# Moving the transposes of x from TensorE to VectorE and a DMA through DRAM

### What is the reference?

```python
proj = einsum('bsd,ed->bse', xn, in_proj_w)          # 1024 tokens, 512 -> 8192 + 8192 + 2048 + 128
hBC = silu(causal_conv4(proj_hBC) + conv_b)          # along the tokens, per channel
hs, Bm, Cm = split(hBC)                              # hs: 128 heads of 64 channels, 8 groups
dt = clip(softplus(dt + dt_bias), 0, 100)
xch = (hs * dt[..., None]).reshape(b, nc, 128, H, 64)
Y_diag = einsum('bzlhn,bzshn,bhzls,bzshp->bzlhp', C, B, L, xch)   # sum over the tokens s
Y_off = ...                                          # the same with the state of the chunk before
y = Y_diag + Y_off + hs * D
out = group_rms_norm(y * silu(gate)) * norm_w
result = x + out @ out_proj_w.T + ffn(xn)
```

### What does the change do?

For 124 of the 128 units (all but the last four of the last group) TensorE's four transposes go. VectorE transposes the unit in 32x32 blocks within its quadrants of 32 partitions (`turn`) into `x_blocks`; SyncE stores that to DRAM (`park`, 256 KB) and reads it back with four DMAs of 64 KB, in pieces of 512 B, so that the blocks come to the partitions of their tokens (`load_x`) in `x_rows`; VectorE then multiplies `x_rows` by dt instead of the PSUM bank. `x_blocks` and `x_rows` have one buffer each, the DRAM tensor has four slots of which two are used. `turn` comes 4 quarters ahead of the product, the load waits for the product of the unit before.

```diff
+def by_blocks(g, u):
+    return not (g == G - 1 and u >= ALONE)
...
+        x_blocks = sb("x_blocks", [P, 4, 4, SQ])
+        x_rows = sb("x_rows", [P, 4, 4, SQ])
...
+                def park(g, u):
+                    sp.wait_ge(s_turn, g * UNITS + u + 1)
+                    sp.dma_start(parked[u % 2], x_blocks[:, :, :, :].rearrange("p b c i -> p (b c i)")
+                                 ).then_inc(s_parked, 16)
+                def load_x(g, u):
+                    sp.wait_ge(s_parked, 16 * (g * UNITS + u + 1))
+                    wait(sp, s_xdt, g * UNITS + u)
+                    for b in range(4):
+                        sp.dma_start(x_rows[b * SQ:(b + 1) * SQ, :, :, :].rearrange("k a c i -> k a (c i)"),
+                                     parked[u % 2].rearrange("(a k) (b r) -> b k a r", a=4, b=4)[b]
+                                     ).then_inc(s_rows, 16)
+                def x_tile(a, first):
+                    for late in (0, 1):
+                        x = a - first + late * TILES
+                        if x >= 0 and x % 2 == 0 and x // 2 < J:
+                            return late, x // 2
+                    return None
                 def group(g, late):
                     for a in range(TILES):
...
                         if late or a >= 4:
                             load_tile(g, a)
+                        at = x_tile(a, 8)
+                        if at and (late or not at[0]) and by_blocks(g - at[0], 2 * at[1]):
+                            load_x(g - at[0], 2 * at[1] + 1)
+                        at = x_tile(a, 6)
+                        if at and (late or not at[0]) and by_blocks(g - at[0], 2 * at[1]):
+                            park(g - at[0], 2 * at[1])
+                        at = x_tile(a, 7)
+                        if at and (late or not at[0]) and by_blocks(g - at[0], 2 * at[1]):
+                            park(g - at[0], 2 * at[1] + 1)
+                            load_x(g - at[0], 2 * at[1])
...
                         at = member_at(t, 9, 2)
-                        if at and (late if at[0] else new):
+                        if at and (late if at[0] else new) and not by_blocks(g - at[0], at[1]):
                             transpose_x(g - at[0], at[1])
...
+                def turn(g, u):
+                    j, n = u // 2, u % 2
+                    dve.wait_ge(s_silu, g * CONVS + 4 + u + 1)
+                    wait(dve, s_parked, 16 * (g * UNITS + u))
+                    dve.transpose(x_blocks[:, :, :, :].rearrange("p b c i -> p c b i"),
+                                  x_tokens(j, n * HT, (n + 1) * HT).rearrange("p (c b k) -> p c b k", c=4, b=4)
+                                  ).then_inc(s_turn, 1)
                 def times_dt(g, u):
                     j, n = u // 2, u % 2
-                    dve.wait_ge(s_xt, g * UNITS + u + 1)
                     if u == 0:
                         dve.wait_ge(s_tab, 16 * (g + 1))
-                    dve.tensor_tensor(xdt[:, u % 2, :, :, :],
-                                      ps[:, BANK_X, :].rearrange("p (c e f) -> p c e f", c=4, e=2),
-                                      dt_g[:, 4 * n:4 * n + 4, 2 * j:2 * j + 2].unsqueeze(3)
+                    if by_blocks(g, u):
+                        dve.wait_ge(s_rows, 64 * (g * UNITS + u + 1))
+                        wait(dve, s_y, g * UNITS + u - 1)
+                        to = xdt[:, n, :, :, :].rearrange("p c e (d i) -> p c (e d) i", d=2)
+                        of = x_rows[:, :, :, :].rearrange("p a c i -> p c a i")
+                    else:
+                        dve.wait_ge(s_xt, u - ALONE + 1)
+                        to = xdt[:, n, :, :, :]
+                        of = ps[:, BANK_X, :].rearrange("p (c e f) -> p c e f", c=4, e=2)
+                    dve.tensor_tensor(to, of, dt_g[:, 4 * n:4 * n + 4, 2 * j:2 * j + 2].unsqueeze(3)
                                       .to_broadcast([P, 4, 2, HP]), ALU.mult).then_inc(s_xdt, 1)
...
                         at = member_at(t, 10, 2)
                         if at and (late if at[0] else new):
                             times_dt(g - at[0], at[1])
+                        at = member_at(t, 6, 2)
+                        if at and (late if at[0] else new) and by_blocks(g - at[0], at[1]):
+                            turn(g - at[0], at[1])
```

More of the change, by code:

```diff
@@ L56 @@
 UNITS = 2 * J
+SQ = 32
 EXTRA = 8
@@ L161, in wait, with build @@
         eng.wait_ge(sem, value)
-def build(nc, x, w_in, w_out, w_gate, w_up, w_down, decays, tables, out):
+def build(nc, x, w_in, w_out, w_gate, w_up, w_down, decays, tables, parked, out):
     with ExitStack() as whole:
@@ L191, in build @@
         mixer(nc, ps, xn_hi, xn_lo, acc, mask, ident, ones1, w_raw, w_hi, w_lo, par,
-              s_wraw, s_whi, s_wlo, w_in, w_out, decays, tables, out)
+              s_wraw, s_whi, s_wlo, w_in, w_out, decays, tables, parked, out)
 def prologue(nc, ps, xn_hi, xn_lo, acc, mask, ident, ones1, w_raw, w_hi, w_lo, par,
@@ L696, in mixer @@
 def mixer(nc, ps, xn_hi, xn_lo, acc, mask, ident, ones1, w_raw, w_hi, w_lo, par,
-          s_wraw, s_whi, s_wlo, w_in, w_out, decays, tables, out):
+          s_wraw, s_whi, s_wlo, w_in, w_out, decays, tables, parked, out):
     with ExitStack() as ctx:
@@ L744, in mixer @@
         s_xt = sem("s_xt")
+        s_turn = sem("s_turn")
+        s_parked = sem("s_parked")
+        s_rows = sem("s_rows")
         s_xdt = sem("s_xdt")
@@ L842, in _ @@
                 load_rows(G - 1, 12)
+                load_x(G - 1, ALONE - 1)
                 load_tile(G, 0)
@@ L889, in transpose_x @@
                     pe.wait_ge(s_silu, g * CONVS + 4 + 2 * j + n + 1)
[L890 to L893, removed]
+                    pe.wait_ge(s_g, g * UNITS)
+                    pe.wait_ge(s_xdt, g * UNITS + u)
                     for c in range(4):
@@ L1361 @@
     tables = nc.dram_tensor("tables", (G, P, TOK * HG), F32).ap()
+    parked = nc.dram_tensor("parked", (4, P, HT), F32).ap()
     out = nc.dram_tensor("out", (T, HID), F32, kind="ExternalOutput").ap()
-    build(nc, **args, decays=decays, tables=tables, out=out)
+    build(nc, **args, decays=decays, tables=tables, parked=parked, out=out)
     r = run_bass_kernel_spmd(nc, [arrays], core_ids=[0])
```

### Where does the old version spend its time?

One profiled execution on the slowest core, in us unless ns is written; L12 is line 12 of the kernel. 1 busy time (PEld: TensorE's weight loads), 2 busy tenths in 40 slices (PEclk: granted clock), 3 DMA queues, 4 the chain that ended last, 5 costly groups with the idle time before them and its releaser, 6 DMA issues.

```text
span 1619.2 us, 24905 instructions
## 1 busy us (share of the span) xinstructions
PE 1588.4 (98%) x8436; PEld 1260.1 (78%) x8436; DVE 1220.0 (75%) x1777; ACT 1169.8 (72%) x2876; POOL 1061.9 (66%) x686
## 2 busy tenths in 40 slices
PE   6999999999999999999999999999999999999997
PEld 5678777787777877787777877787777877787776
DVE  7962667776878688777878687777877688777876
ACT  5412598858887588848887688858887688858883
POOL 1900278856877478756877577756876577756875
PEclk9999999999999999999999999999999999999999
DMA  7000232222222323222322233222322222223221
GB/s 281 1 27 33 83 111 93 92 77 60 92 92 79 103 92 93 91 70 64 109 90 80 82 105 99 75 68 95 108 92 78 71 93 92 79 77 99 92 79 66
DMA packets 67759, 140.20 MB, mean 87 GB/s; under 512 B 5456, under 2 KB 7504, under 8 KB 67632
## 3 DMA queue, kind: packets, MB, share of 16 engines
q1 hardware_dynamic: 67632, 138.61, 26.5%
HBM read 134.65 MB, written 3.93 MB: 86 GB/s over the span
## 4 chain that ended last, share of the span: by engine, by line
PE 84%; ACT 2%; DVE 1%; POOL 1%; issue 1%; DMA 0%; DVEq 0%; ACTq 0%
PE ps L862 47%; PE ps L931 7%; PE ps L929 7%; PE ps L930 7%; PE ps L878 7%; PE ps L896 4%; PE ps L882 3%; PE ps L906 1%; ACT dec L1016 1%; PE ps L938 1%; PE ps L907 0%; POOL dec L1259 0%; DMA c_row<-decays 0%; ACT dec L1026 0%; ACT dec L1022 0%
## 5 line engine op out<-in xcount | busy, mean ns | idle before, releaser
L1259 POOL TENSOR_TENSOR dec<-dec,cb 128x768 f32<-128x768 f32 x256 | 490.3, 1916 | 246.8 <-ACT dec L1026 246.3
L1094 DVE SCALAR_TENSOR_TENSOR cv<-ps,par,cv 128x510 f32<-128x510 f32 (+2 forms) x456 | 340.1, 746 | 208.8 <-ACT cv L1000 198.0
L862 PE MATMUL ps<-xn_hi,w_hi 128*128 128x512 f32 x1152 | 329.0, 407 | 2.2 <-PEq L289 1.1
L1016 ACT ACTIVATE dec<-c_row,tok_g 128x128 f32<-128x128 f32 x1024 | 325.2, 392 | 1.7 <-issue 1.4
L862 PE MATMUL ps<-xn_lo,w_hi 128*128 128x512 f32 x1152 | 316.3, 396 | 0.0
L862 PE MATMUL ps<-xn_hi,w_lo 128*128 128x512 f32 x1152 | 316.3, 396 | 0.0
L862 PEld LDWEIGHTS ps<-xn_hi,w_lo 128*128 128x128 f32 x1152 | 217.2, 189 | 53.1
L862 PEld LDWEIGHTS ps<-xn_lo,w_hi 128*128 128x128 f32 x1152 | 216.6, 188 | 52.5
L862 PEld LDWEIGHTS ps<-xn_hi,w_hi 128*128 128x128 f32 x1152 | 204.7, 189 | 40.1 <-POOL w_lo L1249 1.6
L1249 POOL TENSOR_TENSOR w_lo<-w_raw,w_hi 128x512 fp32r<-128x512 f32 x143 | 200.1, 1400 | 27.9 <-ACT w_hi L973 27.9
L1268 POOL TENSOR_TENSOR g_lo<-zs,g_hi 128x512 fp32r<-128x512 f32 x96 | 132.1, 1377 | 130.3 <-ACT g_hi L1037 130.3
(11 more groups left out here) (146 smaller groups left out, 2491.2 us busy)
## 6 DMA issues: line engine op xcount, KB each, us to landing
c_row<-decays SPq DMA_DIRECT2D x128, 512.0 KB, 4.7
w_raw<-w_in SPq DMA_DIRECT2D x146, 260.0 KB, 2.8
wo_raw<-w_out SPq DMA_DIRECT2D x32, 513.0 KB, 3.7
raw_g<-w_gate SPq DMA_DIRECT2D x4, 688.0 KB, 10.8
raw_u<-w_up SPq DMA_DIRECT2D x4, 688.0 KB, 14.7
raw_d<-w_down SPq DMA_DIRECT2D x3, 768.0 KB, 18.2
acc<-x SPq DMA_DIRECT2D x4, 512.0 KB, 5.6
out<-acc SPq DMA_DIRECT2D x8, 256.0 KB, 2.0
```

Source lines behind the costliest of these rows:

```text
L862: mm = pe.matmul(ps[:, t % 3, :], w[:, tile % 2, k, :], v[:, k, n * HT:(n + 1) * HT], start=(w is w_hi and v is xn_hi and k == 0), stop=(w ...
L1016: down = act.activation(dec[:, d, 2 * b + e, 2 * z, :], c_row[:, u % 2, e, c:c + P], ACT.Relu, bias=c_g[:, t, h:h + 1], scale=-1.0)
L1094: tap = dve.scalar_tensor_tensor(out=cur, in0=taps_view(ps[:, t % 3, :], 0, S - d), scalar=par[:, tile, 3 - d:4 - d], in1=cur, op0=ALU.mul ...
L1259: pool.tensor_tensor(v, v, cb[:, 2 * n + b, :, :].rearrange("p c l -> p (c l)") .unsqueeze(1).to_broadcast([P, 2, 3 * P]), ALU.mult).then_ ...
```

### What were the times without the change?

| | before |
|---|---|
| time, median of 3 (lowest to highest) | 1622.02 us (1621.2 to 1622.22) |
| time of the profiled execution | 1620.97 us |
| its span | 1619.2 us |
| PE busy | 1588.4 us, 98% |
| DVE busy | 1220.0 us, 75% |
| ACT busy | 1169.8 us, 72% |
| POOL busy | 1061.9 us, 66% |
| chain that ended last, PE's share | 84% |
| of it the transposes (L896) | 4% |
| DMA queue q1, share of 16 engines | 26.5% |

### Did it help?

| | before | after |
|---|---|---|
| time, median (lowest to highest) | 1621.64 us (1621.2 to 1622.22) | 1779.43 us (1777.68 to 1784.99) |
| time of the profiled execution, its span | 1620.97, 1619.2 us | 1780.67, 1778.9 us |
| PE busy | 1588.4 us, 98% | 1593.4 us, 90% |
| DVE busy | 1220.0 us, 75% | 1381.3 us, 78% |
| ACT, POOL busy | 1169.8, 1061.9 us | 1174.7, 1087.4 us |

The account below looks back on a forecast made before the run. The prediction took TensorE to bound the kernel: 1622 us, less 56 for transposes leaving its queue, plus 14 given back by busy VectorE and ScalarE, makes 1580 us, range 1561 to 1638 us.

Parts of the forecast that it names:

- the 14 that the forecast had allowed: Dense stretches: VectorE and ScalarE have nearly no room, TensorE sometimes waits for a bank freed late; gives back about 14 us.
- TensorE bounds the kernel; 56 us leave its queue.: TensorE, busy all 172.00 us of a one-group stretch, loses four transposes in 124 units, 0.45 us each: 56 us.
- A turn costs 0.69 us like other operations.: VectorE's 124 added block transposes, priced like its other 128x512 operations at 0.69 us: 86 us, 11 us more per group.
- A load must land within 8.88 us and needs 4 to 7; nearly always that is enough.: Trip through DRAM: the 256 KB load needs 4 to 7 us of about two quarters, 8.88 us, so stays off the path.
- The strongest other way, late loads and 1690 us,: Loads queued behind row loads land 2 to 3 us late; VectorE stalls, net 1 us lost per unit; slower: chance 0.18.
- Its half: Half of the late loads' net loss of some 1 us per unit, forecast to give about 1640 us.

### Why was the prediction wrong?

The kernel took 1779.43 us instead of 1621.64, where 1580 us and a gain had been forecast. The main cause is that the loads of x come back late, because they are issued late: with nothing but SyncE's list reordered (the store and load of x ahead of the same tile's row and weight loads, the w_out load one tile later), the kernel took 1658.24 us and VectorE's wait for `x_rows` fell from 157.1 to 12.1 us. That is 121 us of the 199 us between forecast and measurement. The other 78 us are 13 by which taking out all transposing earned less than the 56 us forecast, 23 for the block transposes, 41 for the product out of SBUF and 15 unexplained, less the 14 that the forecast had allowed.

The runs by what they change (the one without any transposing was measured once; before took 1620.6 to 1621.6 us in every series):

| step | time us | difference |
|---|---|---|
| before | 1621.6 | |
| without any transposing | 1579.2 | -42 |
| that with the turns alone added | 1601.8 | +23 to 1579.2 |
| that with the product out of SBUF alone added | 1620.2 | +41 to 1579.2 |
| the full change with the reordered queue | 1658.2 | +15 to 1579.2 + 23 + 41 |
| the change as made | 1779.4 | +121 to 1658.2 |

- **"TensorE bounds the kernel; 56 us leave its queue."** The mechanism held, the size was too large. Without any transposing the kernel gained 42 us. TensorE's busy time fell by 51.5 us, 0.42 us a unit where 0.45 was taken, and TensorE stood idle 9.7 us more; its share of the chain that ended last fell from 84% to 52%, so other engines set the pace before all was earned.
- **"A turn costs 0.69 us like other operations."** Right: 0.70 us. But the turns alone, added to the kernel without any transposing, cost it 23 us, and the forecast had 14 us for all that is given back.
- **The product was not priced at all.** The sum had it unchanged, although the diff moves its operand from PSUM to SBUF. It went from 683 to 1294 ns (1495 with the reordered queue), and alone that cost 41 us, as much as the matmuls' removal earned. With both operands in SBUF it stands still until the GpSimd operation it began in has ended: 2.35 us beside GpSimd's 2.10 us operation, 0.69 us with GpSimd idle, and all 67 products of the changed kernel that took over 0.9 us ended 0.54 to 0.55 us after such an operation. Out of PSUM, in the kernel with the turns alone, 112 of 128 began inside a GpSimd operation and none took over 0.70 us. The Trainium skill, page "SBUF — State Buffer", section "SBUF: two separate sides", says that VectorE with two SBUF inputs and a GpSimd operation that reads SBUF take one port pair in turn, for whole instructions. The trace agrees, by the 67 products just named. By that rule the diff alone foretold the slower product.
- **"A load must land within 8.88 us and needs 4 to 7; nearly always that is enough."** This is the step that failed. The durations were right: 3.0 us for the store, and from the first issue of a load's four pieces to the last landing 5.2 us on average in even units and 3.6 in odd ones (4.0 and 3.8 with SyncE's list reordered). The start was wrong. It was taken as the moment when the data and the buffer are ready, but SyncE issues in order, and the store of the odd unit and the load of the even one stood behind a weight load or w_out load that waits for `w_lo` or `wo_lo`: 271 of the 319 us that passed, over 62 odd units, from the end of the block transposes to the issue of the store. One example: ready at 914.74 us, issued at 924.19 and 924.72, landed for a product at 931.07. On average an even unit's load landed 13.5 us after the product before, against the 8.88 us of the forecast; with the list reordered it was 7.0 us.
- **The strongest other way, late loads and 1690 us,** had the right symptom (2.8 us in each of 57 waits) and the wrong place: not behind row loads in the DMA, but behind a semaphore wait in the issuing queue. Its half is also 1628 us and not 1640, if its 1690 is 1566 + 124. And it was too small. The trace suggests why beside the slow product: a late load feeds back. One standstill of VectorE holds up the gated y, so ScalarE's `g_hi` (its wait for VectorE's zs went from 18.1 to 214.5 us), GpSimd's `g_lo` and the `w_lo` behind it, and that is what SyncE waits for before it issues the next load. The order of this loop is read from the trace; it was not broken at another point than SyncE's list.

What stays open: the last 15 us between the two VectorE costs added up and the full change with the reordered queue. 12.1 us of waiting for odd units' loads are in it, and the two costs on VectorE need not add up. The kernel with both and no trip took 1679.2 us, measured once, and doesn't settle it: it has a wait of its own, worth 11.8 us of VectorE's standing still, and VectorE is busy 25.6 us longer in it than in the full kernel with the reordered list. The reorder moved two things, the pair of store and load and the w_out load, and what each is worth wasn't told apart.

### What carries over to other kernels?

A transfer starts when its issuing queue comes to it, not when its data are ready: before a DMA is put on a path between two steps of an engine, list every semaphore wait ahead of it in that queue and when each ends. When work moves off the bounding engine, price not only the new operations but the old ones whose operands move, above all from PSUM to SBUF beside a busy GpSimd. And where the next engines are busy for three quarters of the bounding one's time or more (here 131 and 137 of 172 us), reckon that what leaves the first is earned only in part (42 of 51.5 us here), and that what goes to the second is paid in part although it has idle time (23 of 87 us).

### What did the runs show of the hardware?

A pause of TensorE also costs its clock. In the changed kernel, after VectorE's standstill that ended at 883 us, PE was idle for 5.22 us, and the windows (us, busy PE, PEld, DVE, ACT, POOL, PEclk, DMA share, GB/s) show the granted clock fall from 1.00 to 0.50, the 1.2 GHz level:

```profile
880.00:884.00 4.00, 3.24 (x14) 2.25 (x12) 0.71 (x2) 0.00 (x0) 0.00 (x0) 1.00 1.07 343
884.00:888.00 4.00, 0.00 (x0) 0.00 (x0) 3.90 (x7) 1.93 (x5) 1.22 (x1) 0.66 0.43 145
888.00:892.00 4.00, 3.54 (x8) 2.81 (x9) 3.19 (x6) 4.00 (x13) 3.44 (x3) 0.50 0.00 0
```

The first matmuls after it start 0.42 us apart, those of 894 us 0.23 us:

```profile
888.47 0.76 PE L972 MATMUL ps<-wo_hi,g_hi 128*128 128x512 f32 x1 [5.22 <-POOL g_lo L1328]
889.03 0.63 PE L973 MATMUL ps<-wo_lo,g_hi 128*128 128x512 f32 x1
889.45 0.63 PE L974 MATMUL ps<-wo_hi,g_lo 128*128 128x512 f32 x1
...
894.65 0.40 PE L973 MATMUL ps<-wo_lo,g_hi 128*128 128x512 f32 x1
894.88 0.39 PE L974 MATMUL ps<-wo_hi,g_lo 128*128 128x512 f32 x1
```

From 200 us on, PE has 25 such pauses of over 3 us in the changed kernel, 127 us in all, and none with SyncE's list reordered. Over the span the granted clock was 0.957, with the reordered list 0.994, before 0.997. That is how PE could be busier after (1593.4 us) than before (1588.4) with fewer matmuls. With the reordered list the same 7940 matmuls kept it busy for 1557.0 us, so an estimate of what the lower clock added to its busy time is 36 us. Part of the 121 us is this, and how much of the 36 us reaches the kernel's time wasn't measured.
